# Edge numbers scattered by rank into a list that all partitions share equally, in a two-layer GraphSAGE kernel

**Profiler page.** One profiled execution on the slowest core, in us unless ns is written; L12 is line 12 of the kernel. 1 busy time (PEld: TensorE's weight loads), 2 busy tenths in 40 slices (PEclk: granted clock), 3 DMA queues, 4 the chain that ended last, 5 costly groups with the idle time before them and its releaser, 6 DMA issues. The chain is left out here.

```text
span 2851.9 us, 65820 instructions
## 1 busy us (share of the span) xinstructions
PE 2704.7 (95%) x13987; PEld 2294.4 (80%) x14157; DVE 2474.1 (87%) x9474; ACT 2175.2 (76%) x8065; POOL 1611.1 (56%) x1695
## 2 busy tenths in 40 slices
PE   7999999999999999999999999999999699989897
PEld 6777777888888888888888888888888577777775
DVE  6989999888888888888888888999998799999997
ACT  6667777787787787878778778888888477777776
POOL 1011003777777777777777764544450477777776
PEclk9999999999999999999999999999999899999999
DMA  6677767777777777777777767777777456666664
GB/s 206 236 250 244 243 211 242 237 249 245 238 248 245 239 244 244 244 247 244 247 242 244 244 230 246 256 258 254 255 258 244 145 163 188 193 191 194 192 194 127
DMA packets 311245, 650.23 MB, mean 228 GB/s; under 512 B 64490, under 2 KB 181322, under 8 KB 311190
## 3 DMA queue, kind: packets, MB, share of 16 engines
q1 hardware_dynamic: 210336, 499.67, 51.3%
q0 software_dynamic: 67072, 119.14, 15.1%
q10 hardware_dynamic: 33782, 30.82, 3.2%
HBM read 355.23 MB, written 300.98 MB: 230 GB/s over the span
## 5 line engine op out<-in xcount | busy, mean ns | idle before, releaser
L698 PE MATMUL ps_z1b<-w1s_sb,xT_tile 128*128 128x256 f32 x1560 | 370.2, 380 | 10.6 <-DVEq L1071 4.5
L698 PE MATMUL ps_z2b<-w2s_sb,hT 128*128 128x256 f32 x1560 | 370.7, 381 | 6.6 <-ACT hT L820 5.3
L698 PE MATMUL ps_z1a<-w1s_sb,xT_tile 128*128 128x256 f32 x1568 | 371.8, 380 | 3.5 <-DMA xT_tile<-xT 1.7
L698 PE MATMUL ps_z2a<-w2s_sb,hT 128*128 128x256 f32 x1568 | 370.7, 379 | 2.2 <-ACT hT L820 1.4
L636 POOL DMA_INDIRECT got<-edge_records,e_idx x232 | 222.0, 957 | 208.8 <-DVE e_idx L1008 138.7
L698 PEld LDWEIGHTS ps_z2b<-w2s_sb,hT 128*128 128x128 f32 x1560 | 297.5, 191 | 46.7 <-ACT hT L820 4.4
L698 PEld LDWEIGHTS ps_z2a<-w2s_sb,hT 128*128 128x128 f32 x1568 | 298.0, 190 | 43.3 <-ACT hT L820 2.8
L698 PEld LDWEIGHTS ps_z1a<-w1s_sb,xT_tile 128*128 128x128 f32 x1568 | 299.0, 191 | 38.1
L698 PEld LDWEIGHTS ps_z1b<-w1s_sb,xT_tile 128*128 128x128 f32 x1560 | 297.5, 191 | 38.0
L1277 POOL DMA_INDIRECT gathered<-h_all,get_idx x224 | 224.8, 1003 | 154.0 <-DVE get_idx L1450 84.9
L1066 DVE BATCH_NORM_STATS2 stats<-o_tile 128x6 f32<-128x256 f32 x782 | 294.4, 418 | 13.5
(11 more groups left out here) (180 smaller groups left out, 6888.8 us busy)
## 6 DMA issues: line engine op xcount, KB each, us to landing
xT_tile<-xT SPq DMA_DIRECT2D x195, 512.0 KB, 4.9
x_tile<-x SPq DMA_DIRECT2D x195, 512.0 KB
h_all<-h_tile SPq DMA_DIRECT2D x195, 512.0 KB, 5.9
out<-o_tile SPq DMA_DIRECT2D x195, 512.0 KB
self_x<-own ACTq DMA_DIRECT2D x225, 128.0 KB
h_all<-col_out SPq DMA_DIRECT2D x225, 128.0 KB
own<-h_all SPq DMA_DIRECT2D x225, 128.0 KB
x_own<-self_x SPq DMA_DIRECT2D x225, 128.0 KB
```

Of the source, the lines that this page charges most:

```text
L698: last = te.matmul(z[:, r, :], aT[:, r, h, :], w[:, h, :], start=False, stop=(r == 1 and h == H - 1), skip_group_check=seeded)
```

**Old kernel.**

- median of 3 runs: 2852.09 us (2850.66 to 2855.64)
- profiled execution: time, span: 2853.69 us, 2851.9 us
- mean granted TensorE clock: 0.991 of full speed
- busy: PE, DVE, ACT, POOL: 2704.7, 2474.1, 2175.2, 1611.1 us
- rows fetched by column gathers of one kind: 224 indirect DMAs (28 blocks of 8)

**Task.**

```python
N = 100000; E = 125000          # 12,500 random edges in both directions, and one self-loop per node,
                                # sorted by dst (stable, so a node's loop comes last)
def _sage_conv(x, src, dst, Wl, bl, Wr, num_nodes):
    agg = jax.ops.segment_sum(x[src], dst, num_segments=num_nodes)
    cnt = jax.ops.segment_sum(jnp.ones((src.shape[0],), x.dtype), dst, num_segments=num_nodes)
    mean = agg / jnp.maximum(cnt, 1.0)[:, None]
    out = mean @ Wl.T + bl + x @ Wr.T
    norm = jnp.linalg.norm(out, axis=-1, keepdims=True)
    return out / jnp.maximum(norm, EPS)

h = _sage_conv(x, src, dst, W1l, b1l, W1r, n)
h = jax.nn.relu(h)
h = _sage_conv(h, src, dst, W2l, b2l, W2r, n)
x = _layernorm(x + h)           # x is [100000, 256] f32
```

**Change tried.** Each pass still takes the eight largest keys of every partition. But now it does not store them as that partition's own columns: it adds the partition's first edge number, and GpSimd scatters the eight numbers of each partition (eight indirect DMAs of 128 numbers of four bytes) to a list in DRAM, at an address worked out from the number's rank over all partitions. Ranks come from two small matrix products of the counts (`below`, `onesf`). The list is then loaded back as [128, 1000], so that every partition holds equally many columns: the number of blocks is the total over 1,024, rounded up. There are two passes per round of the sweep, of three steps each (max; add and copy of addresses; match_replace), and the number of rounds with passes is the largest count over 16. One more plain round lies between the passes and the columns. Since the edges of a partition are no longer its own 977, what crosses from one partition to the next is read from two more gathered records (`end_records`), and `records` works out the end flags for the crossing run with three more small operations per block. The record store moves from GpSimd's queue to SP's (six parts), and the zero fill of unused blocks and the crossing redirect move from before the columns to behind them on GpSimd; the fill goes up to 26 blocks in place of 32.

```diff
-PASSES = PAIRS // 2
+PASSES = 2
+BESIDE = 40
+WIDE = MAXB * CB
+LONG = (MAXB + PASSES) * CB
...
-FEWB = 32
+FEWB = 26
...
 # GpSimd
-            pool.wait_ge(record_ready, 1)
-            for part in range(PARTS):
-                at = slice(part * EPR // PARTS, (part + 1) * EPR // PARTS)
-                pool.dma_start(recs.rearrange("(p e) r -> p e r", p=P)[:, at, :], record[:, at, :]).then_inc(record_out, 16)
-                alone_wait(pool, record_out, 16 * part + 16, v["mark"])
...
+            with pool.Fori(0, listings) as i:
+                for n in range(PASSES):
+                    alone_wait(pool, a_made, PASSES * i + n + 1, v["mark"])
                     for q in range(CB):
+                        nc.gpsimd.indirect_dma_start(listed_at, bass.IndirectOffsetOnAxis(a_idx[n][:, q:q + 1], 0),
+                                                     a_val[n][:, q:q + 1], None,
+                                                     bounds_check=P * WIDE - 1, oob_is_err=False).then_inc(scattered[n], 16)
+            for n in range(PASSES):
+                alone_wait(pool, scattered[n], 16 * CB * listings, v["mark"])
+            pool.dma_start(v["order"][:, 2 * CB:], listing).then_inc(listing_moved, 16)
+            alone_wait(pool, record_out, 16 * PARTS, v["mark"])
+            alone_wait(pool, ends_made, 1, v["mark"])
+            for n in range(2):
+                nc.gpsimd.indirect_dma_start(ends_rec[:, n, :], None, recs,
+                                             bass.IndirectOffsetOnAxis(ends_idx[:, n:n + 1], 0)).then_inc(ends_got, 16)
...
 # VectorE, prepare: the number of blocks
+                    then(ve.tensor_copy(totals[:], spread[:, 0:2]))
+                    then(ve.tensor_scalar(per_i[:], totals[:, 1:2], float(P * CB - 1), None, ALU.add))
+                    then(ve.tensor_scalar(per_i[:], per_i[:], (P * CB).bit_length() - 1, None, ALU.logical_shift_right))
+                    then(ve.tensor_scalar(v["nb_i"][:, 0:1], per_i[0:1, :], 1.0, None, ALU.max))
...
 # VectorE, keys of a block
-                ve.tensor_scalar(v["e_f"][:], key, v["edge0"][:, 0:1], None, ALU.add).then_inc(key_step, 1)
-                dve.wait_ge(key_step, i + 1)
-                ve.tensor_scalar(v["e_idx"][:], v["e_f"][:], 0.0, None, ALU.max).then_inc(e_made, 1)
+                ve.tensor_scalar(v["e_idx"][:], key, -1.0, 0.0, ALU.add, ALU.max).then_inc(e_made, 1)
...
 # VectorE, records of a block
-                ve.tensor_tensor(coming[:, 4, :], got[:, :, ENDF], valid[:], ALU.mult)
                 ve.tensor_tensor(v["end_f"][:], got[:, :, END], valid[:], ALU.mult).then_inc(conv_step, 1)
-                dve.wait_ge(conv_step, 3 * i + 1)
+                dve.wait_ge(conv_step, 5 * i + 1)
+                ve.scalar_tensor_tensor(coming[:, 4, :], got[:, :, DST], f_run[:, 0:1], v["end_f"][:], ALU.is_equal,
+                                        ALU.mult).then_inc(conv_step, 1)
+                dve.wait_ge(conv_step, 5 * i + 2)
+                ve.tensor_tensor(v["end_f"][:], v["end_f"][:], coming[:, 4, :], ALU.subtract).then_inc(conv_step, 1)
+                ve.tensor_tensor(base_of[:], coming[:, 3, :], coming[:, 4, :], ALU.mult).then_inc(bases_step, 1)
...
+                ve.tensor_tensor(f_bases[:], f_bases[:], base_of[:], ALU.add).then_inc(bases_step, 1)
...
 # VectorE, passes
-                n = PASSES * i + k // 2
-                if k % 2 == 0:
+                part, steps = k // (PAIRS // PASSES), PAIRS // PASSES
+                n = PASSES * i + part
+                if k % steps == 0:
                     alone_wait(dve, pass_step, 2 * n, v["mark"])
                     ve.max(v["best"][:], v["key"][:]).then_inc(pass_step, 1)
-                else:
+                if k % steps == 1:
+                    if not isinstance(i, int):
+                        dve.wait_ge(scattered[part], 16 * CB * i)
                     dve.wait_ge(pass_step, 2 * n + 1)
-                    ve.tensor_copy(v["order"][:, bass.ds(CB * n + 2 * CB, CB)], v["best"][:])
+                    ve.tensor_scalar(a_val[part][:], v["best"][:], v["edge0"][:, 0:1], 1.0, ALU.add, ALU.add)
+                    ve.tensor_copy(a_idx[part][:], address[:, bass.ds(CB * n, CB)]).then_inc(a_made, 1)
+                if k % steps == 2:
                     ve.match_replace(v["key"][:], v["best"][:], v["key"][:], 0.0).then_inc(pass_step, 1)
```

More of the change, by code:

```diff
@@ L21 @@
 MAXB = -(-EPR // CB)
-REC = 6
-SRC, DST, SAME, BASE, END, ENDF = range(REC)
+REC = 5
+SRC, DST, SAME, BASE, END = range(REC)
 KEPT = 5
@@ L139, in edge_buffers @@
     return {
-        "di": sb("dst_ints", [P, EPR + 3], I32), "si": sb("src_ints", [P, EPR + 1], I32),
-        "df": sb("dst_f", [P, EPR + 3]), "sf": sb("src_f", [P, EPR + 1]),
-        "last": sb("last", [P, EPR + 1]), "lself": sb("lself", [P, EPR + 1]), "tmp": sb("tmp", [P, EPR + 1]),
+        "di": sb("dst_ints", [P, LONG], I32), "si": sb("src_ints", [P, LONG], I32),
+        "df": sb("dst_f", [P, EPR + 3]), "sf": sb("src_f", [P, LONG]),
+        "last": sb("last", [P, LONG]), "lself": sb("lself", [P, EPR + 1]), "tmp": sb("tmp", [P, EPR + 1]),
         "listed": sb("listed", [P, EPR]),
-        "record": sb("record", [P, EPR, REC]), "pos1": sb("pos1", [P, EPR]),
+        "record": sb("record", [P, EPR, REC]), "pos1": sb("pos1", [P, LONG]),
         "cnt": sb("cnt", [P, 1]), "cmax": sb("cmax", [P, 1]), "nbi": sb("nbi", [1, 1], I32),
-        "f_has": sb("f_has", [P, 1]), "f_tmp": sb("f_tmp", [P, 1]),
+        "f_has": sb("f_has", [P, 1]), "f_run": sb("f_run", [P, 1]), "f_goes_on": sb("f_goes_on", [P, 1]),
+        "f_bases": sb("f_bases", [P, CB]), "base_of": sb("base_of", [P, CB]), "f_sum": sb("f_sum", [P, 1]),
+        "totals": sb("totals", [P, 2]), "per_i": sb("per_i", [P, 1], I32), "per_f": sb("per_f", [P, 1]),
+        "per_neg": sb("per_neg", [P, 1]), "per_inv": sb("per_inv", [P, 1]), "widen": sb("widen", [P, 1]),
+        "slots_left": sb("slots_left", [P, 1]), "slot_first": sb("slot_first", [P, 1]), "slot_last": sb("slot_last", [P, 1]),
+        "below": sb("below", [P, P]),
+        "a_val": [sb(f"a_val{n}", [P, CB]) for n in range(PASSES)],
+        "a_idx": [sb(f"a_idx{n}", [P, CB], I32) for n in range(PASSES)],
+        "ends": sb("ends", [P, 2]), "ends_idx": sb("ends_idx", [P, 2], I32), "ends_rec": sb("ends_rec", [P, 2, REC]),
         "l_has": sb("l_has", [P, 1]), "l_dst": sb("l_dst", [P, 1]),
@@ L386, in dense_and_first @@
     record, pos1, cnt, cmax, nbi = (edges[n] for n in ("record", "pos1", "cnt", "cmax", "nbi"))
-    over = pos1
-    f_has, f_tmp, l_has, l_dst = (edges[n] for n in ("f_has", "f_tmp", "l_has", "l_dst"))
+    f_has, f_run, f_goes_on, l_has, l_dst = (edges[n] for n in ("f_has", "f_run", "f_goes_on", "l_has", "l_dst"))
+    f_bases, base_of, f_sum = (edges[n] for n in ("f_bases", "base_of", "f_sum"))
+    totals, per_i, per_f, per_neg, per_inv, widen = (
+        edges[n] for n in ("totals", "per_i", "per_f", "per_neg", "per_inv", "widen"))
+    slots_left, slot_first, slot_last, below = (edges[n] for n in ("slots_left", "slot_first", "slot_last", "below"))
+    a_val, a_idx, ends, ends_idx, ends_rec = (edges[n] for n in ("a_val", "a_idx", "ends", "ends_idx", "ends_rec"))
+    listing, address = v["listing"], di
+    listed_at = listing.rearrange("p (w o) -> (p w) o", o=1)
     diag, onesf, f_num = (edges[n] for n in ("diag", "onesf", "f_num"))
@@ L426, in counts, with all_passes, loops @@
         nb = eng.value_load(v["nb_i"][0:1, 0:1], min_val=1, max_val=MAXB)
-        n1 = eng.value_load(v["nb_i"][0:1, 5:6], min_val=0, max_val=TRI - 7 - EARLY) + 1
-        np = eng.value_load(v["nb_i"][0:1, 6:7], min_val=0, max_val=-(-MAXB // PASSES) - 1) + 1
+        n1 = eng.value_load(v["nb_i"][0:1, 5:6], min_val=0, max_val=TRI - 8 - EARLY) + 1
+        np = eng.value_load(v["nb_i"][0:1, 6:7], min_val=0, max_val=BESIDE - 1) + 1
         return nb, n1, np
-    def loops(eng, step, finale=None, prepare=None, passes=None, between=None, block_end=None, alone=None):
+    def all_passes(eng):
+        return eng.value_load(v["nb_i"][0:1, 7:8], min_val=0, max_val=-(-MAXB // PASSES) - 1) + 1
+    def loops(eng, step, finale=None, prepare=None, passes=None, between=None, block_end=None, alone=None,
+              passes_left=None):
         for i in range(EARLY):
@@ L438, in loops, with pass_steps @@
         nb, n1, np = counts(eng)
-        with eng.Fori(0, np) as i:
+        def pass_steps(i):
             for k in range(PAIRS):
@@ L443, in loops @@
                     passes(i, k)
+        pass_steps(0)
+        with eng.If(np > 1):
+            with eng.Fori(1, np) as i:
+                pass_steps(i)
+        if passes_left:
+            passes_left(np)
         np = np + EARLY
@@ L448, in loops @@
                 between(k)
-        np = np + 1
-        for k in range(PAIRS):
-            step(np, k)
+        for later in (1, 2):
+            for k in range(PAIRS):
+                step(np + later, k)
```

(157 more changed lines are left out.)

124 lines of the change are left out of this document (56 added, 68 removed).

**Predicted.** Three stages in turn set the end: passes (VectorE), rounds with columns (TensorE), layer 2 (chain from gather to VectorE). 2852 - 56 - 63 + 1 = 2734 us; predicted 2735 us, range 2718 to 2758 us.

**After the run.** Change in run time: -4.2%.

The changed kernel takes 2733.61 us (2732.0 to 2734.82), against 2853.65 us for the kernel before over the same set of runs: a ratio of 0.958, 95% interval 0.9563 to 0.9596, or 120 us less. The profiled execution has a span of 2731.3 us.

The account below looks back on a forecast made before the run.

Parts of the forecast that it names:

- three rounds turn from 43.2 us to 24.6 us, 56 us less: Sweep: 25 blocks in place of 28 turn three rounds with columns into plain ones, 3 x 18.6 = 56 us less.
- passes and plain rounds come out even: Sweep: 14 rounds of two passes, some 380 us, against 386 us for ten pass rounds and four plain ones.
- layer 2 loses 3 x 21.0 = 63 us: Layer 2: three blocks fewer at 21.0 us each, 63 us less.
- the chain of layer 2 runs from a gather to VectorE: Layer 2: a chain from a gather to VectorE and on sets the end there; no separate size.
- the lookups stay hidden: GpSimd before layer 2: lookups end at about 2130 us, the sweep at 2170 us, so they add no time.
- each pass waits for its scatters: Passes: VectorE waits some 5 us for scatters in each of 28 passes, 140 us back, 2874 us; slower had 0.04.

**Why the prediction was right.**

The forecast was 2735 us and the time 2733.6 us. Its reason held: three blocks fewer. But two of its terms missed, by about 10 us in the sweep and 7 us in layer 2, in opposite directions, and it named the wrong bound for layer 2. That the sum came within 2 us is luck.

**Main cause: three blocks fewer, in both layers.** The number of blocks had been the fullest partition's count over eight (28). With a list that all partitions share it is the total over 1,024 (25). The changed kernel, made to use 28 blocks again and otherwise left alone, took 188 us longer; 70 of them were a wait for GpSimd's lookups, and the other 118 us are 39 us a block, against the 120 us that the change gained. With one block more it took 34 us longer, 38.5 us between the profiled executions.

**The step "three rounds turn from 43.2 us to 24.6 us, 56 us less" held.** A round with columns takes 43.4 us now and a plain one 24.6 us. The 0.16 us more in each of the rounds with columns sum to 4 us over 25 rounds. The new small operations of VectorE stand in those rounds, but what the 0.16 us are was not tried.

**The step "passes and plain rounds come out even" missed.** The forecast priced a round with two passes by VectorE at about 27 us and 14 of them at 380 us, against 386 us for ten rounds of three passes and four plain ones. Its own terms make 6 x 3.6 + 2 x 2.5 = 26.6 us, so 372 us; 26.9 us were measured, 376 us. That is 10 us less than before, and the forecast put it at nothing. It also missed what the order of the passes is worth by itself: with that order alone changed in the kernel before, the sweep's last load came 19.5 us sooner. Its rounds of two passes took 26.2 us where ten rounds of three passes had taken 28.8 us each, so the third pass out of ten rounds gives back 26 us, while two passes in each of four rounds that had been plain (24.6 us) cost only 1.6 us a round. The list then takes half of the gain back: its rounds take 26.9 us, 14 x 0.7 = 10 us more. VectorE was busy 3.0 us more in four such rounds and the rounds were 2.8 us longer, so it has no room in them; TensorE, busy 104.2 of 104.8 us in the rounds without the list, has hardly more, and which of the two paces these was not separated.

**The step "layer 2 loses 3 x 21.0 = 63 us" was mis-sized.** Layer 2 lost 56 us. Three blocks at 21.15 us are 63 us, but the 25 that are left take 21.4 us each, 25 x 0.25 = 6 us, and from GpSimd's last write to the end of the kernel are 10.4 us in place of 6.3. It isn't the list that lengthens the blocks: the kernel before with only the order of its passes changed, and no list, had 21.5 us as well. In both of these the scatter to the output took 1.06 us in place of 1.03. What makes it so, and what the end waits for, stays open.

**The claim that the chain of layer 2 runs from a gather to VectorE named the wrong bound.** Without the multiply-adds for crossing runs VectorE was busy 98.1 us and not 116.1 us of a 128.5 us stretch, and the block went from 21.4 to 21.3 us. GpSimd issues 16 indirect DMAs per block, 1.03 us each and 0.3 us apart, 21.3 us. In the kernel before it is the same: 97 DMAs in 126.3 us, 97.1 us of them and 97 gaps of 0.3 us. Its share of 60% of the whole span hides that; its own view of waits in layer 2 lists gaps of 0.3 us and nothing longer. The Trainium skill, in "Perfetto Trace Analysis", section "What "DMA-bound" means", says that a sequencer track that is solid DMA slices is a bound of its own, and that this window is descriptor generation and not data movement; this trace agrees, but for the gaps of 0.3 us, with GpSimd filled by 1.03 us slices at a DMA share of 0.61. The forecast's sum was untouched, since it took the block from measured spacings.

**The claim that the lookups stay hidden held, by less than it seemed.** They ended at 2116 us (2130 estimated), 51.5 us ahead of layer 2. Some 14 us pass between the last lookup and the first gather in any case: 13 to 15 us in three other kernels where the lookups ended last or nearly so. So 37 us were free. One block more used them up, and 28 blocks waited 70 us.

**The rival that each pass waits for its scatters did not happen.** The code lets a pass wait only for the scatters of the round before. GpSimd issues the eight in about 10 us and then waits 3.5 us for VectorE's next addresses; VectorE's view of waits over the passes holds nothing that a scatter ends.

By the traces the sum is: in the sweep, order of the passes -19.5 us, three rounds -56, list in the passes +10, longer rounds with columns +4, and -3 in the rounds between the stages and the handover that was not taken apart, together -65; in layer 2, three blocks -63, longer blocks +6, the longer end +4, and -3 that was not taken apart, together -56. That is -121 us of span.

**What to carry to other kernels.**

Where columns or blocks are counted by the fullest partition, compare the fullest with the mean first: here 28 against 24.4, and three blocks at 39 us each paid for a scatter, a reload and a second set of records. Price a block in every stage that carries it, by the spacing of one repeated row, and not by busy time. And before moving an engine's work later, look for what it must finish before the next stage: here the lookups' room of 37 us, and not the passes, would have decided had the block count stayed.

**What the runs showed of the hardware.**

GpSimd spends about the same time on an indirect DMA whatever it carries: scatters of 128 numbers of four bytes took 0.97 us each (224 of them), row scatters of 1 KB per partition 1.06 us and gathers of such rows 1.01 us in layer 2, each with 0.3 us between. The numbers of four bytes hardly load the queues: over the passes they are 1.3% of the engines' time.

One operation of VectorE lengthened while GpSimd issued. The normalise step, a pair of [128, 256] operations, took 0.73 us in the gap between two passes' scatters (300.5 + 0.97 us to 305.0 us) and 1.00 and 0.92 us in the midst of them. Timeline of VectorE and of GpSimd of the changed kernel:

```profile
302.66 0.73 DVE L1197 TENSOR_SCALAR o_tile<-o_tile,mv,rstd 128x256 f32<-128x256 f32 x2
306.67 1.00 DVE L1197 TENSOR_SCALAR o_tile<-o_tile,mv,rstd 128x256 f32<-128x256 f32 x2
311.54 0.92 DVE L1197 TENSOR_SCALAR o_tile<-o_tile,mv,rstd 128x256 f32<-128x256 f32 x2
...
300.52 0.97 POOL L663 DMA_INDIRECT listing<-a_val,a_idx  x1 [0.30 <-issue]
304.99 0.97 POOL L663 DMA_INDIRECT listing<-a_val,a_idx  x1 [3.50 <-DVE a_idx L1252]
306.27 0.97 POOL L663 DMA_INDIRECT listing<-a_val,a_idx  x1 [0.30 <-issue]
```

Over four rounds of passes its mean is 430 ns for one against 410 ns in the kernel before with the order of the passes alone changed, which has no scatters (48 of each). That is 0.24 us per round of the 0.7 us that the list adds; the rest is the address copy and the longer value operation, 230 + 171 ns in place of 184 ns, twice a round. The Trainium skill, in "SBUF — State Buffer", section "Who interferes with whom", says that VectorE in a two-port mode and GpSimd share one pair of ports and that whoever comes first keeps the other out for a whole instruction. The longer operations beside the scatters (0.92 to 1.00 us in place of 0.73) agree in kind; that the ports are what lengthens them was not tried.
